# One wide matmul for two narrow ones in an attention's value product, with the halves added on GpSimd

**Profile.** How to read it: one execution, slowest core, us unless ns; L and a number is a source line. 1 busy time by engine, 2 the same in 40 slices (tenths; PEclk the granted TensorE clock), 3 DMA queues, 4 the chain that set the end, 5 groups by cost and what they waited for, 6 DMA issues and landing times.

```text
span 412.8 us, 7366 instructions; the slowest of 8 cores (408.3 to 412.8 us)
## 1 busy us (share of the span) xinstructions
PE 394.0 (95%) x2660; PEld 354.0 (86%) x2660; DVE 328.0 (79%) x532; ACT 269.9 (65%) x454; POOL 247.3 (60%) x143
## 2 busy tenths in 40 slices
PE   6679899999999999999999999999999999999996
PEld 5348689988997999899889979999998987888996
DVE  0599799898988998798889988969966258687853
ACT  1676787787688769767886877677855335434651
POOL 0655699796688778767968786678746210011430
PEclk9998999999999999999999999999999999999999
DMA  7948869756964886497569746746684000024542
GB/s 152 322 106 232 233 149 279 188 125 201 207 178 105 245 227 136 104 269 198 122 160 235 194 102 155 200 108 142 133 237 103 0 2 0 2 52 103 118 112 76
DMA packets 49907, 62.03 MB, mean 150 GB/s; under 512 B 5520, under 2 KB 45072, under 8 KB 49424
## 3 DMA queue, kind: packets, MB, share of 16 engines
q1 hardware_dynamic: 49296, 61.04, 57.9%
q10 hardware_dynamic: 576, 0.52, 0.4%
HBM read 19.60 MB, written 1.05 MB: 50 GB/s over the span
## 4 chain that ended last, share of the span: by engine, by line
PE 60%; DVE 18%; DMA 9%; issue 5%; ACT 4%; SPq 3%; POOL 0%; DVEq 0%; ACTq 0%
PE a_ps L373 32%; PE m_ps L373 14%; PE s_ps L373 13%; DVE turned L910 7%; DMA pt<-turned 6%; DVE pexp L889 4%; SPq L280 3%; DMA x_raw<-x_dram 3%; ACT pexp L740 1%; DVE neg_max L1113 1%; PE s_ps L508 1%; DVE kt L876 1%; DVE qs L876 1%; DVE z L926 1%; ACT pexp L818 1%
## 5 line engine op out<-in xcount | busy, mean ns | idle before, releaser
L1178 POOL TENSOR_TENSOR pt_lo<-pt,pt_hi 128x1024 fp32r<-128x1024 f32 (+2 forms) x50 | 114.8, 2296 | 92.3 <-ACT pt_hi L690 92.2
L910 DVE STREAM_TRANSPOSE turned<-pexp 128x1024 f32<-128x1024 f32 x71 | 147.3, 2075 | 3.7 <-ACT pexp L818 3.7
L373 PE MATMUL a_ps<-v,pt_hi 128*128 128x256 f32 x752 | 139.0, 285 | 3.4 <-POOL pt_lo L1178 1.9
L373 PEld LDWEIGHTS a_ps<-v,pt_hi 128*128 128x128 f32 x752 | 119.4, 192 | 7.5 <-POOL pt_lo L1178 2.9
L373 PE MATMUL a_ps<-v,pt_lo 128*128 128x256 f32 x376 | 106.8, 284 | 0.0
L740 ACT ACTIVATE pexp<-pexp,neg_max 128x1024 f32<-128x1024 f32 x64 | 73.6, 1150 | 35.7 <-DVE neg_max L894 35.3
L889 DVE CUSTOM_DVE_ANT_0 pexp<-s_ps,fixed 128x1024 f32<-128x1024 f32 x64 | 77.8, 1216 | 15.0 <-PE s_ps L373 15.0
L373 PE MATMUL s_ps<-kt,qs 128*128 128x512 f32 x256 | 76.6, 420 | 4.4 <-issue 1.9
L690 ACT ACTIVATE pt_hi<-pt 128x1024 fp32r<-128x1024 f32 (+4 forms) x57 | 53.3, 947 | 34.0 <-DMA pt<-turned 32.7
L373 PEld LDWEIGHTS a_ps<-v,pt_lo 128*128 128x128 f32 x376 | 72.4, 193 | 0.0
L1178 POOL TENSOR_TENSOR in_lo<-pt,in_hi 128x1024 fp32r<-128x1024 f32 x21 | 50.5, 2405 | 22.2 <-ACT in_hi L690 22.0
(11 more groups left out here) (130 smaller groups left out, 466.7 us busy)
## 6 DMA issues: line engine op xcount, KB each, us to landing
pt<-turned SPq DMA_DIRECT2D x280, 128.0 KB, 2.7
x_raw<-x_dram SPq DMA_DIRECT2D x16, 512.0 KB, 5.7
tok<-x_tok_dram SPq DMA_DIRECT2D x15, 512.0 KB, 6.8
kt<-kt SPq DMA_DIRECT2D x7, 512.0 KB, 4.8
tok<-qkv_w_dram SPq DMA_DIRECT2D x1, 768.0 KB, 5.7
out_dram<-u SPq DMA_DIRECT2D x3, 256.0 KB, 2.2
fixed<-consts_dram SPq DMA_DIRECT2D x1, 576.0 KB, 10.0
fixed<-consts_dram SPq DMA_DIRECT2D x1, 512.0 KB, 11.8
```

What stands on the lines that cost most here:

```text
L373: return nc.tensor.matmul(o, a, b, start=start, stop=stop)
L910: nc.vector.transpose(turned_32[:, slot, :, :, :].rearrange("p q a c -> p a q c"), pexp[:, n % 2, :].rearrange("p (a r q) -> p a q r", a=N ...
L1178: nc.gpsimd.tensor_tensor(by_quadrants(pt_lo, layer, n, part), by_chunks(layer, n, part), by_quadrants(pt_hi, layer, n, part).bitcast(F32) ...
```

**Starting point.**

- time, three runs: 414.72, 416.8 and 431.56 us, median 416.8 us
- the profiled execution, time: 414.58 us
- its span on the slowest core: 412.8 us
- TensorE matmul busy: 394.0 us (95%)
- TensorE weight load busy: 354.0 us (86%)
- VectorE busy: 328.0 us (79%)
- ScalarE busy: 269.9 us (65%)
- GpSimd busy: 247.3 us (60%)
- chain that ended last, TensorE's share: 60%
- ... VectorE, DMA, ScalarE, GpSimd: 18%, 9%, 4%, 0%

**Reference program.**

```python
v = jnp.einsum('oc,bcn->bno', Wv, xf)
q = jnp.einsum('ic,bcn->bni', Wq, xf)
k = jnp.einsum('ic,bcn->bin', Wk, xf)
relation = jnp.einsum('bni,bim->bnm', q, k) / dist
relation = jax.nn.softmax(relation, axis=-1)
y = jnp.einsum('bnm,bmo->bno', relation, v)
...
u = jnp.einsum('oc,bchw->bohw', Wu, y)
# batch norm of u over the batch, + x, relu; then the second layer:
# group norm, attention with q, k, v of 256 channels, projection, + input
```

**Change tried.** In the first layer, for all tiles but the last two, P's high part is multiplied by v's high and low parts side by side, 512 columns, into a whole bank. P's low part by v's high part goes to the first 256 columns as before. ScalarE also copies the second half of the bank, times 1/sum, to `z_rest`. VectorE writes its difference to `z_diff` instead of z's low part, once both copies of ScalarE are done, and GpSimd adds the two into z's low part. `z_rest` and the second layer's `ut` lie in the memory of `gram_w`; `z_diff` has that of the former `ut`.

```diff
+NARROW = 2
...
+        def is_wide(layer, n):
+            return layer == 0 and n < TILES - NARROW
...
+                    if is_wide(layer, n):
+                        if m > 0:
+                            mm(value_bank(layer, n)[:, 0:C], pt_lo[slot_of(layer, n)][:, m, :],
+                               v[:, slot, m, 0:C], False, False)
+                        last = mm(value_bank(layer, n), pt_hi[slot_of(layer, n)][:, m, :],
+                                  v[:, slot, m, :], m == 0, m == NT - 1)
+                        if m == 0:
+                            mm(value_bank(layer, n)[:, 0:C], pt_lo[slot_of(layer, n)][:, m, :],
+                               v[:, slot, m, 0:C], False, False)
+                        continue
                     last = mm3(value_bank(layer, n)[:, 0:C], pt_hi[slot_of(layer, n)][:, m, :],
...
             def gram_tile(b, j):
-                pe.wait_ge(z_lo_done, n + 1)
+                wait_for_z(n)     # z_whole for a wide tile; the same in turn_z
...
                 nc.scalar.activation(z[:, n % Z_SLOTS, Z_HI:Z_HI + C], a_ps[:, n % 2, 0:C], ACT.Copy,
                                      scale=inv_sum[:, n % NT:n % NT + 1]).then_inc(z_hi_done, 1)
+                if is_wide(0, n):
+                    if n >= 2:
+                        act.wait_ge(z_whole, n - 1)
+                    nc.scalar.activation(z_rest[:, n % 2, :], a_ps[:, n % 2, C:2 * C], ACT.Copy,
+                                         scale=inv_sum[:, n % NT:n % NT + 1]).then_inc(z_rest_done, 1)
...
             def take_z_lo(n):
                 dve.wait_ge(z_hi_done, n + 1)
+                if is_wide(0, n):
+                    dve.wait_ge(z_rest_done, n + 1)
-                nc.vector.scalar_tensor_tensor(tile[:, Z_LO:Z_LO + C], a_ps[:, n % 2, 0:C],
+                low = tile[:, Z_LO:Z_LO + C]
+                nc.vector.scalar_tensor_tensor(z_diff[:, n % 2, :] if is_wide(0, n) else low, a_ps[:, n % 2, 0:C],
...
+            def add_z_rest(n):
+                pool.wait_ge(z_lo_done, n + 1)
+                pool.wait_ge(z_rest_done, n + 1)
+                low = z[:, n % Z_SLOTS, Z_LO:Z_LO + C]
+                nc.gpsimd.tensor_tensor(low, z_diff[:, n % 2, :], z_rest[:, n % 2, :], ALU.add)\
+                    .then_inc(z_whole, 1)
...
-            for g in range(TILES + H_LAG):
-                if g >= H_LAG:
+            for g in range(TILES + Z_LAG):
+                if H_LAG <= g < TILES + H_LAG:
                     take_lo(0, g - H_LAG)
+                if 0 <= g - Z_LAG - 1 < TILES - NARROW:
+                    add_z_rest(g - Z_LAG - 1)
```

More of the change, by code:

```diff
@@ L146, in attention_blocks @@
         u = sb("u", [P, KC, N])
-        ut = sb("ut", [P, 2, C])
+        z_diff = sb("z_diff", [P, 2, C])
         wqk_raw = sb("wqk_raw", [P, KC, P])
@@ L190, in attention_blocks @@
                         for i in range(2))
+        ut = gram_w
+        z_rest = gram_w
         qkv_raw, wp_t = tok[:, 0:3 * KC, :], tok[:, 3 * KC:4 * KC, :]
@@ L218, in attention_blocks @@
             sem(s) for s in ("qk_proj", "z_hi_done", "z_lo_done", "ones_set"))
-        z_doubled = sem("z_doubled")
+        z_doubled, z_rest_done, z_whole = (sem(s) for s in ("z_doubled", "z_rest_done", "z_whole"))
         gram_done, gram_added, gram_summed, gram_weighed, gram_times_w, moments = (
@@ L440, in attend, with wait_for_z @@
                 last.then_inc(values[layer], 1)
+            def wait_for_z(n):
+                if is_wide(0, n):
+                    pe.wait_ge(z_whole, n + 1)
+                else:
+                    pe.wait_ge(z_lo_done, n + 1)
             def gram_tile(b, j):
                 n = NT * b + j
-                pe.wait_ge(z_lo_done, n + 1)
+                wait_for_z(n)
                 pe.wait_ge(z_doubled, n + 1)
```

**Forecast.** The prediction took TensorE to set the pace, busy 49.79 of 50 us. A gain of 3.2 us against 1 to 4 us of stalls came to no change: 416.5 us, range 411 to 424.

**After the run.** The kernel needs nearly the same time, 0.44% less.

The change makes the kernel a little faster: 414.15 us median of 20 runs, against 416.11 us median of 20 runs of the kernel before. The ratio is 0.9956, with a 95% interval of 0.9938 to 0.9975, that is 1.0 to 2.6 us less, and well within 2%.

What follows compares the result with a forecast made beforehand.

Steps and rivals of the forecast that it cites:

- What TensorE gains: TensorE's tile loop: 8 fused matmul pairs save about 6 ns each, 0.05 us a tile, 3.2 us in 62 tiles.
- Stalls by the added work: VectorE's subtraction waits for ScalarE's second copy: 9 to 20 us of delays, nearly all absorbed, 1 to 4 us of stalls.
- The add on GpSimd: GpSimd's added 256 columns a tile: estimated 0.65 us, GpSimd at some 45 of 50 us, mostly taken by 31.0 us idle.
- The other side: All four engines near 90% wait; half of VectorE's 0.5 us tile delay reaches TensorE: 428 us; over 2% slower: 0.18.

**Why the prediction was nearly right, and where it was off.**

The forecast was no change: 416.5 us, 411 to 424, with 3.2 us gained on TensorE and 1 to 4 us of new stalls. Measured were 414.15 us and a ratio of 0.9956 (0.9938 to 0.9975), so the time lies in the range and within 2%, but it is a small gain and not nil.

- **What TensorE gains.** The forecast took 119 ns for a matmul of 256 columns and 232 ns for one of 512 from the chain, so 6 ns for each fused pair and 0.05 us a tile. (62 times 0.05 is 3.1 and not 3.2.) The loop over a tile's keys fell from 2.86 to 2.82 us (2.78 in some tiles). This is the cause of the gain: the wide matmuls alone, without the added copy and add, ran at 0.9894 (0.981 to 0.9978) of before, and with the pairs taken apart again in six of eight chunks and all the added work kept the kernel was at 1.0007 (0.996 to 1.0054). The cores' spans averaged 410.4 us before, 406.7 with the wide matmuls alone and 410.5 with the pairs taken apart. So the gain of TensorE's part was not smaller than the forecast's 3.2 us.
- **A wait that the forecast left out.** It counted the saving of all 62 tiles. But when VectorE also makes the low parts of the next image's k and q, it sets the pace for three tiles, and TensorE then waits for it before it can use the PSUM bank `m_ps`, six times in the run. These three tile periods lasted 12.76 us before, 12.75 after, and 12.74 in a kernel whose loop was cut to 2.75 us by leaving out half of the columns of P's low part's matmuls. So the savings of 18 of the 62 tiles turn into wait: on the eight cores that wait was 1.0 to 1.8 us in all before, 2.1 to 2.9 after, and 2.0 to 2.5 with the wide matmuls alone. The count of the other 44 tiles at 0.05 us, 2.2 us, is rough: from VectorE's 13th scale of scores to its 61st, at full clock, the median core took 223.4 us before and 220.7 with the wide matmuls alone, 2.7 us less in 48 tiles. The wide matmuls alone thus gained more than this count gives, and where the rest comes from is open.
- **Stalls by the added work.** The mechanism was right, and the term was probably too large. The forecast let VectorE's wait for ScalarE's second copy add 9 to 20 us of idle time (43 delays of 0.2 to 0.5 us are 8.6 to 21.5), nearly all of it absorbed, and charged 1 to 4 us: 2.9, if its sum starts from the 416.8 us of three runs (416.8 - 3.2 + 2.9 = 416.5). The copy with its wait costs about 1 us (1.1, give or take 0.6), at the low end of the forecast: without the add on GpSimd, but with the copy and the wait, the cores' spans averaged 407.8 us, and with the wide matmuls alone 406.7. In the same stretch from the 13th to the 61st scale the median core took 221.8 us with the whole change, 222.4 without the add, and 220.7 with the wide matmuls alone. Most of it was absorbed, as forecast: from 100 to 300 us VectorE's idle time at the subtraction rose from 8.2 to 12.1 us, and the one before the scores fell from 11.2 to 5.2. Where VectorE had little slack, in the last image, it was not: there a tile took VectorE 3.92 us, and 3.75 with the wide matmuls alone.
- **The add on GpSimd.** No price of it is seen: without it the ratio was 0.9952 (0.9923 to 0.9981), against 0.9956 with it. Its length was estimated at 0.65 us and is 0.75, and GpSimd came to 47.39 of 50 us where 45 were forecast.
- **The other side**, 428 us by four engines near 90% waiting for each other, didn't come: from 200 to 250 us VectorE, ScalarE and GpSimd were busy for 46.02, 41.80 and 47.39 us, and TensorE still for 49.67.
- **What stays open.** How the roughly 1 us of the copy adds up over the run, and how much of the last image's longer tiles reaches the end. VectorE's wait for the copy was not taken away in any run. Nor is it shown why a fused pair saves 6 ns.

The Trainium skill, "TensorE: Matmul & The Clock Gate", section "Back-to-back issue gap", has the gap of an isolated matmul as columns / 2.4 GHz plus 2.5 ns, by which fusing a pair would save an estimated 2.5 ns; for a stream in which every matmul has its own weight load it has about 131 ns for 512 columns. The trace agrees with neither: it has 119 and 232 ns, longer than the 109 and 216 of that formula and than the 131 of the stream, and a saving of 6 ns. The measurement decides.

**What to carry to other kernels.**

Fusing two matmuls with the same stationary operand into one of twice the columns saved here only 6 ns of 238: take such a price from start to start in the chain, at two widths that the kernel already has. Then count only the tiles in which that engine sets the pace; an average busy share of 99% hides the places where another engine's burst of work sets it and the saving turns into a wait. Added work on an engine with slack, even to 47 of 50 us, can cost nothing that is seen if its result is needed much later, as the sum that GpSimd writes is here. Added work that another engine waits for in every tile is different: ScalarE's second copy, 0.46 us long, made VectorE's tile 0.17 us longer where VectorE had no slack, and cost about 1 us of the gain.

**What the runs showed of the hardware.**

A matmul of 128 fp32r columns cost about 110 ns to the next, one of 256 cost 119, and one of 512 cost 232, each with a weight load of its own. So halving 256 columns saved 9 ns, and doubling them cost 113. The Trainium skill, "TensorE: Matmul & The Clock Gate", section "LDWEIGHTS (loading the stationary operand)", gives a weight load as its columns / 1.2 GHz, an estimated 107 ns for 128. The 110 ns measured would agree with a load of the next weights that has to fit behind the running matmul, but no run here tells that from a slower rate of narrow fp32r matmuls.

The duration of one record says little of this: the 128-column matmul is drawn 0.22 us long with 0.06 us to the next, and only the distance over a whole chunk, 0.35 us, shows its cost.
